# A graph network's edge pass: transposes that lag by one chunk, and attribute loads moved into the node stage

**Profiler page.** How to read it: one execution, slowest core, us unless ns; L and a number is a source line. 1 busy time by engine, 2 the same in 40 slices (tenths; PEclk the granted TensorE clock), 3 DMA queues, 4 the chain that set the end, 5 groups by cost and what they waited for, 6 DMA issues and landing times.

```text
span 5078.3 us, 37180 instructions
## 1 busy us (share of the span) xinstructions
PE 2354.8 (46%) x9731; PEld 1630.6 (32%) x9731; DVE 2873.4 (57%) x3973; ACT 1757.3 (35%) x3487; POOL 3057.9 (60%) x3248
## 2 busy tenths in 40 slices
PE   3545445454535444444443444444543444444444
PEld 2333334343413332322332323333332333333233
DVE  3666656575535555655644555655553656555555
ACT  1333334343423333333332333333332333333333
POOL 3556655566266666666546666666644666666662
PEclk8666666667556666666656666666655666666665
DMA  2443434344323322332312323323321333232331
GB/s 62 115 114 113 117 107 118 106 122 115 99 62 94 98 89 89 95 98 86 97 45 77 94 89 94 98 89 94 90 85 36 98 94 98 90 94 90 97 94 57
DMA packets 307124, 469.66 MB, mean 92 GB/s; under 512 B 169423, under 2 KB 175305, under 8 KB 306892
## 3 DMA queue, kind: packets, MB, share of 16 engines
q1 hardware_dynamic: 200286, 356.83, 20.3%
q0 software_dynamic: 103552, 109.52, 10.6%
q10 hardware_dynamic: 3054, 0.71, 0.1%
HBM read 217.93 MB, written 248.86 MB: 92 GB/s over the span
## 4 chain that ended last, share of the span: by engine, by line
another core or an unknown queue 44%; ACT 18%; PE 12%; DVE 11%; issue 11%; DMA 1%; POOL 1%; DVEq 1%; ACTq 0%; SPq 0%; POOLq 0%
PE pT L801 6%; ACT sw_out L614 5%; DVE S L1117 4%; DVE W L1121 3%; ACT r L599 3%; ACT decay L606 3%; ACT pX L602 2%; ACT u L601 2%; PE pX L785 2%; PE pX L790 2%; DVE pX L1119 1%; ACT pX L608 1%; DVE M L1100 1%; POOL zsrc L521 1%
## 5 line engine op out<-in xcount | busy, mean ns | idle before, releaser
L521 POOL DMA_INDIRECT zsrc<-z_rows,idx_all x3136 | 2960.3, 944 | 1779.4 <-issue 955.3
L801 PE MATMUL pT<-ident,S 128*128 128x128 f32 x1568 | 600.1, 393 | 2084.8 <-DVE W L1121 1468.6
L614 ACT ACTIVATE sw_out<-pT 128x512 f32<-128x512 f32 x784 | 425.2, 594 | 2429.0 <-remote 1753.5
L1117 DVE TENSOR_TENSOR_SCAN S<-decay,S,pX 128x512 f32<-128x512 f32 x296 | 378.3, 1278 | 1222.1 <-ACT decay L606 1053.0
L801 PEld LDWEIGHTS pT<-ident,S 128*128 128x128 f32 x1568 | 338.2, 216 | 2158.3 <-issue 2001.1
L785 PE MATMUL pX<-attr_pair,edge_w 128*128 128x512 f32 x592 | 553.4, 1034 | 323.4 <-ACT attr_pair L593 291.3
L801 PE MATMUL pT<-ident,W 128*128 128x128 f32 x1568 | 574.0, 376 | 0.0
L790 PEld LDWEIGHTS pX<-ident,zsrc 128*128 128x128 f32 x2368 | 455.6, 268 | 342.8 <-issue 257.8
L790 PE MATMUL pX<-ident,zsrc 128*128 128x128 f32 x2368 | 434.9, 345 | 69.7 <-DMA zsrc<-z_rows,idx_all 69.7
L1100 DVE TENSOR_TENSOR_SCAN M<-pR,M,u 128x512 f32<-128x512 f32 x296 | 375.7, 1269 | 107.5 <-ACT u L601 78.9
L1121 DVE TENSOR_TENSOR_SCAN W<-decay,W,pX 128x512 f32<-128x512 f32 x296 | 378.9, 1280 | 10.4
(11 more groups left out here) (201 smaller groups left out, 3224.7 us busy)
## 6 DMA issues: line engine op xcount, KB each, us to landing
sw_rows<-sw_out SPq DMA_DIRECT2D x392, 512.0 KB
attr_pair<-attr_cols SPq DMA_DIRECT2D x153, 512.0 KB
zsrc<-z_rows,idx_all POOLq DMA_INDIRECT x3136
attr_in<-in_edge_attr_dram SPq DMA_DIRECT2D x196, 128.0 KB
attr_cols<-attr_pair SPq DMA_DIRECT2D x49, 512.0 KB
max_cols<-M SPq DMA_DIRECT2D x49, 256.0 KB
z_rows<-z SPq DMA_DIRECT2D x25, 125.0 KB
node_sw<-sw_rows,row_idx POOLq DMA_INDIRECT x100
```

The costliest lines, as they stand in the source:

```text
L521: pool.indirect_dma_start(zsrc[c % RING][:, t4, h, :], None, z_rows, bass.IndirectOffsetOnAxis(idx_all[:, h, t4, c:c + 1].bitcast(U32), 0) ...
L614: act.activation(sw_out[c % 2][:, :, 2 * b:2 * b + 2, :, :].rearrange("p h t s c -> p (t s) h c"), pT[b][:, :].rearrange("p (a h c) -> p a ...
L801: last = pe.transpose(pT[b][:, at:at + P], scanned[c % 2][:, t4:CH:SUB], ident[:, :])
L1117: v.tensor_tensor_scan(S[s][:, :], decay[s][:, :], msg[:, :], S[s1][:, CH - 1:CH], ALU.mult, ALU.add).then_inc(s_done, 1)
```

**Timings so far.**

| what | before |
| --- | --- |
| median of 3 runs (lowest to highest) | 5074.55 us (5046.22 to 5089.83) |
| the profiled execution: time, span | 5080.14 us, 5078.3 us |
| busy: TensorE, VectorE, ScalarE, GpSimd | 46%, 57%, 35%, 60% of the span |
| mean granted TensorE clock | 0.657 of full speed |
| DMA over the span | 469.66 MB, 92 GB/s |
| chain that ended last, largest parts | an unknown queue 44%, ScalarE 18%, TensorE 12%, VectorE 11%, issue 11% |

**Reference program.**

```python
def _genconv(h, edge_attr, src, dst, w1, b1, g1, bb1, w2, b2, t):
    msg = jax.nn.relu(h[src] + edge_attr) + EPS_MSG
    m = msg * t
    seg_max = jax.lax.stop_gradient(jax.ops.segment_max(m, dst, num_segments=N))
    ex = jnp.exp(m - seg_max[dst])
    denom = jax.ops.segment_sum(ex, dst, num_segments=N)
    alpha = ex / (denom[dst] + 1e-16)
    agg = jax.ops.segment_sum(msg * alpha, dst, num_segments=N)
    out = h + agg
    z = jax.nn.relu(_layernorm(out @ w1 + b1, g1, bb1))
    return z @ w2 + b2
...
h = _genconv(h, e, src, dst, ...)
for i in range(1, L):
    z = jax.nn.relu(_layernorm(h, ln_g[i], ln_b[i]))
    h = h + _genconv(z, e, src, dst, ...)
```

**Patch.** Two places change. In layers 1 to 3, TensorE's loop runs `add_nodes(c)`, then `falls` and `add_edges` of chunk c + 1, then `back(c - 1)`; before, `back(c - 3)` stood ahead of `falls`, `add_edges` and `add_nodes` of chunk c. And the six first attribute loads of layer 1, which the DMA-issuing engine SP gave out at the end of layer 0's edge loop, now stand behind the two seam loads, each behind the gathers of one group of node rows.

```diff
@@ first_layer (SP)
-                for q in range(PAHEAD):
-                    sp.wait_ge(cols_stored[q], 16 * PUSES)
-                    sp.wait_ge(x_mm, done(2 * (NPAIR - PRING + q) + 1))
-                    load_cols(q)
-
@@ end_layer (SP)
                 sp.dma_start(seam_sw1[:, :], seam_row_ap).then_inc(seam_in, 16)
+                if first_layer_end:
+
+                    for q in range(PAHEAD):
+                        sp.wait_ge(node_in[q], 16 * GROUPS[q][1])
+                        sp.wait_ge(cols_stored[q], 16 * PUSES)
+                        sp.wait_ge(x_mm, done(2 * (NPAIR - PRING + q) + 1))
+                        load_cols(q)
                 zg = value(sp, l * NG)
                 for j in range(NG):
                     sp.wait_ge(z_ready, zg + (j + 1))
@@ layer (TensorE)
                 else:
-                    add_nodes(0)
-                    for c in range(1, 3):
-                        falls(c)
-                        add_edges(c)
+                    for c in range(NCH):
                         add_nodes(c)
-                    for c in range(3, NCH):
-                        back(c - 3)
-                        falls(c)
-                        add_edges(c)
-                        add_nodes(c)
-                    for c in range(NCH - 3, NCH - 1):
-                        back(c)
+                        if c + 1 < NCH:
+                            falls(c + 1)
+                            add_edges(c + 1)
+                        if c >= 1:
+                            back(c - 1)
                 back(NCH - 1)
```

More of the change, by code:

```diff
@@ L60 @@
 PAHEAD = PRING - 1
+assert PAHEAD <= NG
 M_STORES = ((NPAIR + 1) // 2, NPAIR // 2)
```

**Estimate beforehand.** The prediction took GpSimd, full with issuing gathers in layers 1 to 3, as the bound, so the reorder gains nothing; 5074.55 us less 5 us for the moved loads gave about 5070 us, range 5020 to 5125.

**Outcome.** New time over old: 1.0146, so slower.

The change made the kernel slower: 5145.64 us (5119.98 to 5167.01, 10 runs) against 5069.43 us (5046.22 to 5095.28, 10 runs), a ratio of 1.0146 with a 95% interval of 1.0119 to 1.0173. The profiled execution has a span of 5148.7 us, 70.4 us more than before.

The account below looks back on a forecast made before the run.

Parts of the forecast that it names:

- GpSimd's gathers, gaps and stops fill layer 1: Layer 1, 400 us: 265.7 us of gathers, 86 of gaps, 50 of stops (the gather queue's own), together 402 us.
- ScalarE's long waits are the stores of two chunks before: ScalarE's 327.3 us in 29 waits for something outside the engines are stores of two chunks before, and stay.
- The node matmuls come a chunk later, which touches only the gather buffers, and four buffers stay just ahead of GpSimd: Layers 1 to 3: gather buffers come free roughly one chunk later, still just ahead of GpSimd's next use; no cost.
- The strongest way to slower: GpSimd waits for buffers that come free later: Half a microsecond on each of 294 chunks would give 5220 us; chance 0.16 for slower by over 1%.
- The transposes had no queue of node matmuls to be freed from: TensorE's transposes already begin 0.1 us after an 11.24 us wait, when the second sum ends; no node matmuls stand ahead.
- The moved loads gain 5 us once: Six attribute loads behind layer 0's last stores shorten GpSimd's 41.07 us wait before the node rows by about 5 us.

**Why the prediction was wrong.**

The main cause of the slower time is that the new order of TensorE makes other engines wait closely for its node matmuls, whose counts often reach them late while GpSimd issues gathers back to back. Before the change the node matmuls could run three chunks ahead of the sums, and ScalarE's messages found their counts there; it was the transposes' late counts that ScalarE waited for. In the two traces, from 50 us into layer 1 to the end, ScalarE's idle time before the messages grew from 45 to 730 us, and that before the copies of the transposed sums fell from 2189 to 1511 us. These two nearly cancel. The loss shows on GpSimd, whose stops are waits for the same counts: from the 13th chunk of layers 1 to 3 on there were 176 of them instead of 88, and they took 1.87 us a chunk instead of 1.48. They came after 24 gathers (three chunks) before and mostly after 8 or 16 since. This fits the code, where the node matmuls may now run only two chunks ahead of the sums, so that fewer chunks pass with each round of late counts; but that link is argued, and how the loss divides between ScalarE's waits and GpSimd's no run shows. In the steady state the balance is 0.4 us on each chunk, 11.23 to 11.64 us, 110 us over three layers, of which shorter starts of these layers gave back 27 us.

Three runs tie the loss to the new order and the dense gathers together. The new order without the moved loads gave 5131.11 us, 1.2% over the kernel before. With two gathers a chunk instead of eight (the other six left out) the same order cost 0.4% (3439.52 against 3426.84 us), and ScalarE's waits for late counts were gone.

Point by point:

- *GpSimd's gathers, gaps and stops fill layer 1.* As arithmetic this held. What followed from it did not: the stops were taken for the gather queue's own, of one number and length. They are waits for the node matmuls' count, the only thing inside a layer that the code makes these gathers wait for. After the change there were 32 in 700 us instead of 20, and no longer of one length or every 24 gathers. With two gathers a chunk in the new order, 1503 us of GpSimd's idle time before the gathers ended on those matmuls by name.
- *ScalarE's long waits are the stores of two chunks before.* Wrong, and this is the step that failed first. I took "remote" (a wait whose releaser the profile cannot name) for a DMA because the code has a store in that wait. All 139 such waits before copies in layers 1 to 3 ended 80 to 88 ns after an update of the transposes' count. In one of them, of 12.95 us, no DMA moved a byte in the last 2 us, and with the same stores and fewer gathers no such wait was left. They were the transposes' counts. Read so, they would have warned that TensorE's counts come up to some 10 us late, and that one more of them must not be put on the chain.
- *The node matmuls come a chunk later, which touches only the gather buffers, and four buffers stay just ahead of GpSimd.* Here the sum lacks a term, 0.4 us on each chunk: it put the later node matmuls at nothing. Their other reader, ScalarE's messages, was given no wait, and waited 730 us instead of 45; and GpSimd's stops did grow, by 0.39 us a chunk.
- *The strongest way to slower: GpSimd waits for buffers that come free later.* GpSimd did wait more, and the price of half a microsecond a chunk came near the 0.4 us measured, but the number of buffers was not what set it. A fifth buffer under the new order left it at 5158.54 us, and taking one away from the kernel before left that at 5058.01 us, a ratio of 0.9983 (0.9952 to 1.0013).
- *The transposes had no queue of node matmuls to be freed from.* This held in the steady state. At a layer's start they had: a layer's first six chunks became 6 to 13 us shorter in layers 1 to 3.
- *The moved loads gain 5 us once.* Not seen: the wait ahead of the node rows was 40.84 us for 41.07 us, and the new order with the loads put back took 5131.11 us, a ratio of 1.0119 (1.0068 to 1.0170) to the kernel before, where the whole change had 1.0146 (1.0119 to 1.0173). Layer 0 itself was 13.5 us shorter in the profiled execution, but it was also 10 us shorter with the loads put back, so that is not theirs.

One page fits this reading. The Trainium skill, Perfetto Trace Analysis, section "Tensor Engine Instruction (MATMUL, LD_WEIGHTS)", says that the profile's end of a matmul is an estimate and that the count is pushed only after PSUM has acknowledged the writes. The traces agree that the two are different events: in the kernel before, 0.1 us lay between them at one transposed chunk (2443.6 us) and 9.4 us at another (2460.7 us). What held the second one no run here shows: whether the matmuls ended late or their counts travelled late stays open.

**What to carry to other kernels.**

Where counts arrive late, as here, a reorder that puts a producer closer to its reader is priced by how late the producer's count arrives and not only by how long its work is: look for the same engine's other counts in the trace and see how long after the work their readers start. When a wait ends on a releaser that the profile can't name, list everything that the code waits for there, and test each against the trace (which semaphore was updated just before, did a DMA move in the last microseconds?) before giving it to one. More buffers for a gather can be a loss when the engines behind it make much of their progress as it pauses: here the fifth buffer cost the kernel before 0.9%.

**What the runs showed of the hardware.**

With eight gathers of 128 rows to a chunk, issued 1.25 us apart, TensorE's counts were often late: in layers 1 to 3, from the seventh chunk to the last but one, before the change a median of 1.39 us and a 90th percentile of 10.8 us from the transposes' modelled end to the copy, and at the start of layer 1, where GpSimd filled its buffers, some 43 us (transposes at 1435.53 us, copy at 1480.29 us). In the steady state of the kernel before, the late counts of node matmuls that came in a stop of GpSimd came 3.55 to 3.85 us after the end of GpSimd's last gather, in eight of ten cases. Not all counts were held: from the 13th to the 94th chunk of layers 1 to 3 before the change, 99 of 246 copies started within 0.2 us of the transposes' modelled end, 97 of them while GpSimd was issuing; of the other 147, 82 started in a stop of GpSimd and 65 while it was issuing. So issuing alone does not hold every count. With a quarter of the gathers all were prompt (0.10 us). VectorE's count was not late beside them: from the seventh chunk of a layer on, transposes started 0.13 us behind the second sum, in the 10th as in the 90th percentile, before the change and after.

With a longer ring the wait at the start of a layer was longer: the first copy of layer 1 waited 24.62, 45.57 and 52.56 us with three, four and five buffers, and with five the kernel before took 5104.61 us, a ratio of 1.0093 (1.0065 to 1.0120).
